# Int32 codes turned into 8 bit floats by transfers that GpSimd issues, with a float ring of 14 groups

## The edit

The codes of stage g get slots of their own, 40 of 1 KB a partition, of type `F8`. Their loads have an int32 source and an 8 bit float destination, and are issued by GpSimd instead of SyncE: 40 of them among its low parts of stage m, and 120 in stage g, one ahead of its addition in each of the first 120 pairs. `CODE_SCALE` becomes 1, as the slots hold the code's value. The float groups keep their ring, with 14 slots instead of 24, and SyncE loads only a, m and f.

```diff
 GROUP = 2
-RING = 24
+RING = 14
+CODE_SLOTS = 40
...
-CODE_SCALE = 512.0
+CODE_SCALE = 1.0
...
+        self.code_ring = [ctx.enter_context(nc.sbuf_tensor(f"codes{n}", [P, GROUP, NT], F8)) for n in range(CODE_SLOTS)]
+        self.codes_loaded = [nc.alloc_semaphore(name=f"codes_loaded{n}") for n in range(CODE_SLOTS)]
...
-            dram, _, is_codes = self.streams[owner]
-            dst = self.raw[q % RING][:, :, :]
-            eng.dma_start(dst.bitcast(I32) if is_codes else dst, dram[q - self.first_group[owner], :, :, :])\
+            dram, _ = self.streams[owner]
+            eng.dma_start(self.raw[q % RING][:, :, :], dram[q - self.first_group[owner], :, :, :])\
                .then_inc(self.loaded[q % RING], 16)
...
+    def load_codes(self, eng, dram, p):
+
+        if p >= CODE_SLOTS:
+            eng.wait_ge(self.codes_used, GROUP * (p - CODE_SLOTS + 1))
+        eng.dma_start(self.code_ring[p % CODE_SLOTS][:, :, :], dram[p, :, :, :]).then_inc(self.codes_loaded[p % CODE_SLOTS], 16)
+
+    def wait_codes(self, eng, p):
+        eng.wait_ge(self.codes_loaded[p % CODE_SLOTS], 16 * (p // CODE_SLOTS + 1))
...
-        return self.tile("g", t).bitcast(F8).rearrange("p (n f) -> p n f", f=4)[:, :, 0]
+        return self.code_ring[t // GROUP % CODE_SLOTS][:, t % GROUP, :]
... (stage m, GpSimd)
             for n in range(4, M_TILES):
                 st.low(pool, "m", n)
+                if n < 4 + CODE_SLOTS:
+                    st.load_codes(pool, t["g_stream"], n - 4)
... (stage g, SyncE, GpSimd and TensorE)
-            st.load(sp, "g")
...
             def pair(n, k, p):
+                if p + CODE_SLOTS < PAIRS:
+                    st.load_codes(pool, t["g_stream"], p + CODE_SLOTS)
                 if p in FIRST or p in LAST:
                     return
                 wait_z(pool, p)
...
-                st.wait_loaded(pe, "g", 2 * p)
+                st.wait_codes(pe, p)
```

More of the change, by code:

```diff
@@ L159, in __init__ @@
         self.low_of, self.freed, self.first_group, self.first_float = [], [], {}, {}
-        codes, lows = 0, {False: 0, True: 0}
-        for name, (dram, tiles, is_codes) in streams.items():
+        lows = {False: 0, True: 0}
+        for name, (dram, tiles) in streams.items():
             self.first_group[name], self.first_float[name] = len(self.freed), len(self.low_of)
             for g in range(tiles // GROUP):
[L164 to L172, removed]
+                for t in range(g * GROUP, (g + 1) * GROUP):
+                    by_pool = self.by_pool(name, t)
+                    lows[by_pool] += 1
+                    self.low_of.append((self.lo_done[by_pool], lows[by_pool]))
+                self.freed.append(self.low_of[-GROUP:])
         self.issued = 0
@@ L2047, in perceiver_layer @@
 def perceiver_layer(nc, t, out):
-    streams = {"a": (t["a_stream"], A_TILES, False), "m": (t["m_stream"], M_TILES, False),
-               "g": (t["g_stream"], G_TILES, True), "f": (t["f_stream"], F_TILES, False)}
+    streams = {"a": (t["a_stream"], A_TILES), "m": (t["m_stream"], M_TILES), "f": (t["f_stream"], F_TILES)}
     with ExitStack() as ctx:
```

## What the kernel has to compute

```python
def _dequant_matmul(x, qw, scales):
    w = (qw.astype(jnp.float32) - ZERO) * jnp.repeat(scales, GS, axis=0)   # ZERO = 8, GS = 128
    return x @ w
...
q = _dequant_matmul(hidden_states, qw_q, scales_q)      # 2048 x 4096
k = _dequant_matmul(hidden_states, qw_k, scales_k)      # 2048 x 1024
v = _dequant_matmul(hidden_states, qw_v, scales_v)      # 2048 x 1024
... rope, causal softmax of 32 heads over 8 key heads ...
return _dequant_matmul(ctx, qw_o, scales_o)             # 4096 x 2048
```

## Where the time went without the edit

| | |
|---|---|
| time, median of 3 runs | 515.65 us (515.0 to 515.98) |
| profiled execution, span of its slowest core | 516.4 us |
| spans of the 8 cores in it | 505.9 to 516.4 us |
| busy: PE, DVE, ACT, POOL | 415.7, 422.7, 302.5, 311.8 us |
| bytes moved by DMA | 122.26 MB, mean 237 GB/s |

### Its profile

How to read it: one execution, slowest core, us unless ns; L and a number is a source line. 1 busy time by engine, 2 the same in 40 slices (tenths; PEclk the granted TensorE clock), 3 DMA queues, 4 the chain that set the end, 5 groups by cost and what they waited for, 6 DMA issues and landing times. The chain is left out here.

```text
span 516.4 us, 11314 instructions; the slowest of 8 cores (505.9 to 516.4 us)
## 1 busy us (share of the span) xinstructions
PE 415.7 (81%) x3969; PEld 363.5 (70%) x3969; DVE 422.7 (82%) x999; ACT 302.5 (59%) x896; POOL 311.8 (60%) x260
## 2 busy tenths in 40 slices
PE   2859891777899258997989989788989999759786
PEld 2838681755688258887978878777887887648574
DVE  2877639457855986789999999999999999876996
ACT  0445651447656114766666677677787886454761
POOL 0353006564432515887877887877797899743752
PEclk9969897789887667887668799999999999978989
DMA  7999920157864048999979999989999999990001
GB/s 178 341 343 309 325 87 0 23 154 232 278 218 159 0 106 283 284 342 339 302 269 305 331 316 308 326 284 304 328 321 337 341 312 329 349 329 37 1 0 43
DMA packets 37725, 122.26 MB, mean 237 GB/s; under 512 B 7442, under 2 KB 7954, under 8 KB 37412
## 3 DMA queue, kind: packets, MB, share of 16 engines
q1 hardware_dynamic: 34434, 120.45, 71.7%
q10 hardware_dynamic: 3234, 1.09, 1.0%
HBM read 120.99 MB, written 0.52 MB: 235 GB/s over the span
## 5 line engine op out<-in xcount | busy, mean ns | idle before, releaser
L1704 PE MATMUL g_bank<-g_low_XH,ring 128*128 128x128 f16 x768 | 107.5, 239 | 13.7 <-DVE g_low_acc L1427 12.9
L230 POOL TENSOR_TENSOR WL<-ring,WH 128x512 fp32r<-128x512 f32 x54 | 75.1, 1404 | 68.4 <-ACT WH L221 68.3
L1427 DVE SCALAR_TENSOR_TENSOR g_low_acc<-g_bank,g_low_ST,g_low_acc 128x128 f32<-128x128 f32 x380 | 102.2, 339 | 9.4 <-PE g_bank L1705 7.7
L1705 PE MATMUL g_bank<-g_low_XL,ring 128*128 128x128 f16 x768 | 107.6, 240 | 0.0
L1704 PEld LDWEIGHTS g_bank<-g_low_XH,ring 128*128 128x128 fp8e4 x768 | 82.7, 108 | 19.7 <-issue 16.2
L1705 PEld LDWEIGHTS g_bank<-g_low_XL,ring 128*128 128x128 fp8e4 x768 | 83.4, 109 | 1.5 <-issue 1.3
L221 ACT ACTIVATE WH<-ring 128x512 fp32r<-128x512 f32 x116 | 68.1, 626 | 24.9 <-PE f_bank L247 14.1
L230 DVE TENSOR_TENSOR WL<-ring,WH 128x512 fp32r<-128x512 f32 x62 | 58.2, 968 | 26.4 <-ACT WH L221 26.1
L1378 POOL TENSOR_TENSOR g_low_acc<-g_low_acc,g_z 128x512 f32<-128x512 f32 (+1 forms) x54 | 67.8, 1255 | 13.9 <-ACT g_z L1602 7.0
L1704 PE MATMUL g_bank<-g_CH,ring 128*128 128x128 f16 x512 | 62.1, 219 | 6.4 <-DVE g_low_acc L1427 2.0
L1427 DVE SCALAR_TENSOR_TENSOR g_acc_o<-g_bank,g_low_STO,g_acc_o 128x128 f32<-128x128 f32 x248 | 66.3, 342 | 0.1
(11 more groups left out here) (345 smaller groups left out, 908.9 us busy)
## 6 DMA issues: line engine op xcount, KB each, us to landing
ring<-in_g_stream SPq DMA_DIRECT2D x160, 512.0 KB, 7.5
ring<-in_m_stream SPq DMA_DIRECT2D x26, 512.0 KB, 19.2
ring<-in_f_stream SPq DMA_DIRECT2D x24, 512.0 KB, 18.6
ring<-in_a_stream SPq DMA_DIRECT2D x8, 512.0 KB, 15.4
residual<-in_x SPq DMA_DIRECT2D x4, 256.0 KB, 5.3
early<-in_a_read SPq DMA_DIRECT2D x1, 1024.0 KB, 12.3
early<-in_m_read SPq DMA_DIRECT2D x1, 1024.0 KB, 6.0
early<-in_g_scale_rows SPq DMA_DIRECT2D x1, 768.0 KB, 6.5
```

What stands on the lines that cost most here:

```text
L230: eng.tensor_tensor(self.WL[n % PART_SLOTS][:, :], self.tile(name, t), f32(self.WH[n % PART_SLOTS][:, :]), ALU.subtract).then_inc(self.lo_ ...
L1427: dve.scalar_tensor_tensor(out=dst, in0=src, scalar=scale, in1=dst, op0=ALU.mult, op1=ALU.add)\
L1704: pe.matmul(y, codes[:, c], high, start=True, stop=False)
L1705: mm = pe.matmul(y, codes[:, c], low, start=False, stop=True)
```

## Expected

It took VectorE and DMA to pace stage g, with GpSimd becoming slowest through its added issues: 81 us more over 15 sets, nothing counted in stage m, giving 595 us, range 530 to 650, chance of slower 0.88.

## Timing with the edit

New time over old: 1.110, so slower.

| | before | after |
|---|---|---|
| time, median | 515.82 us (515.0 to 519.93, 4 runs) | 573.44 us (572.36 to 574.4, 4 runs) |
| ratio after / before, 95% interval | | 1.110 (1.104 to 1.116) |
| profiled execution, slowest core | 516.4 us | 572.0 us |
| busy: PE, DVE, ACT, POOL | 415.7, 422.7, 302.5, 311.8 us | 417.2, 436.9, 304.3, 387.7 us |
| next stage starts work (release), median of 8 cores | 184.4 us | 215.7 us |

The last four rows are read from the trace of each core. The release is the first row statistics of VectorE in stage g; the products are the matmuls with codes as weights. So, by these medians, the 57 us come from two places of nearly the same size: 31.7 us before stage g begins, and 30.2 us inside it; 5.5 us come back behind it.

A forecast was written before the change was run, and what follows sets the result against it.

The forecast's parts named there:

- The change takes no work from VectorE, so more slots and a denser code buy close to nothing: Stage g: VectorE, busy 49.8 of 50 us, sets the pace and loads wait for free slots, so almost no gain.
- GpSimd has 0.15 us free in a pair of code tiles, and the issues do not fit: Stage g: GpSimd's additions fill 11.3 of 12.5 us a set, leaving 1.2 us; added issues make it slower than VectorE.
- 0.83 us for an issue, 81 us more in stage g: Stage g: estimated issue price makes a set 18.0 us, 5.4 us more, over 15 sets; 21 us at 0.33, 140 at 1.32.
- In stage m 40 issues just fit, and I count nothing there: Stage m: GpSimd busy 39.6 of 75 us has room for 40 issues; ring of 14 stays ahead; no cost counted.
- The strongest way to the other side: the issue leaves GpSimd at once: Stage g: issue fits the free 0.15 us a pair, VectorE keeps the pace, time 515 us; within 0.2% given chance 0.06.

## Review

### Why the prediction had the right sign and size, but only half of the reason

**The cause.** The kernel went from 515.8 to 573.4 us because the codes' transfers are issued by GpSimd. That costs in two ways. First, the end of stage m now waits until the last of GpSimd's 40 early transfers has landed. The engines' work there ended at 189.0 us on the slowest core, the transfer landed at 215.5 and the next stage began at 218.4 us; in the kernel before the gap was 1.0 us. What waits is GpSimd's DRAIN at the end of the stage, 40.0 us long where it had been 2.1, while SyncE's took 0.1 us with its own loads in flight. With 20 slots for codes in place of 40, whose early transfers land in time, the first product of stage g moved from 223.1 back to 193.2 us (191.4 in the kernel before), and the kernel took 553.3 us against 519.9 for the kernel before beside it. Second, in stage g the 120 issues of 0.567 us make GpSimd the slowest engine: busy 49.2 of 50 us, and the stage takes 274.5 instead of 244.3 us. GpSimd had been busy 204.6 us of the stage, so 39.7 were free, and the issues need 68.1: 28.4 us more than there was, beside 30.2 measured. With GpSimd's additions cut to half and all issues kept, the stage took 234.7 us. With 10 slots of unconverted int32 codes, SyncE as the issuer gave 525.3 us and GpSimd 559.3 us: 34.0 us for the issuer and the moments at which it issues.

**"The change takes no work from VectorE, so more slots and a denser code buy close to nothing": right.** VectorE's sums take 338 ns each after, 339 ns before, TensorE's busy time is 417 us against 416, and no kernel of this study was faster than the one before. What was not seen is that the change adds to VectorE's time: with GpSimd busier, VectorE's busy time in stage g rose from 237.5 to 248.5 us for the same instructions, and fell to 227.0 us when GpSimd's additions were halved.

**"GpSimd has 0.15 us free in a pair of code tiles, and the issues do not fit": the conclusion right, the number too small.** The issues did not fit, and GpSimd was busy 49.2 of 50 us where it had been 40.9. But 0.15 us came from eight full additions and one sum of halves (a merge, 0.77 us) in every set of eight pairs. Of the 160 pairs 6 have no addition, 10 have a half one of 0.73 us, and only 12 of the 20 sets have a merge. The 40.9 of 50 us already said that 0.29 us a pair were free; over the stage it was 39.7 us, 0.25 us a pair.

**"0.83 us for an issue, 81 us more in stage g": mis-sized.** The price was an estimate, the middle between the median and the longest of SyncE's issues. The issue measured 0.567 us at the median and 0.791 at most. With 0.567 the same sum, eight additions each with an issue and one merge, gives 8 x 1.89 + 0.77 = 15.9 us a set, 3.4 us more than 12.5, and 51 us for 15 sets; measured were 30. The rest is the free time that was put too low: with 0.25 us free a pair, 120 pairs give 120 x (0.567 - 0.25) = 38 us. Of the last 8 us, some lie in the last 40 pairs, which issue nothing and let GpSimd catch up, and some in the additions, which took 192.5 us in all instead of 198.5; how much each gives was not worked out.

**"In stage m 40 issues just fit, and I count nothing there": the step that failed.** The issues nearly did fit: the stage's work ended at 186.8 us instead of 183.5 (medians of 8 cores). What was left out is that the stage's end is a barrier, and that what GpSimd has issued must land before it. 66 groups of 512 KB had to pass through stage m, 26 before. (The ring of 14 itself did little harm: with the same ring and the codes issued by SyncE the next stage began 1.9 us later than in the kernel before.) The gap at the stage's end grew from 1.0 to 29.7 us, and the first product of stage g came 31.7 us later, more than half of the loss. The overestimate of 51 us in stage g and this omission, with 5.5 us given back at the end, leave the forecast of 595 us only 22 us from the measured time: it came that near because two errors cancelled. The range of 530 to 650 us was wide enough to hold the time with either error alone, so that it held says little for the account of stage m.

**"The strongest way to the other side: the issue leaves GpSimd at once": did not happen.** The Trainium skill, "DMA: Bandwidth & Descriptors", section "Anatomy of one DMA — SWDGE (gpsimd) path", calls the descriptor generation small and variable. In the trace the whole issue holds GpSimd for 0.567 us, small beside a landing of 6.3 us, and yet 68 us of GpSimd's time in 120 pairs. The Trainium skill, "SBUF — State Buffer", section "A bandwidth-pool intuition that's wrong (but worth ruling out)", has about 620 ns for a transfer from GpSimd alone and about 3100 ns beside a VectorE copy. If that is the time of the issue, the first is near the 567 ns here; of the second nothing is seen, as no issue took over 791 ns although VectorE was busy for 248.5 of 274.5 us in stage g.

### What to carry to other kernels

Before transfers are moved to GpSimd, price them twice: by the time that each issue takes from GpSimd's own work (0.57 us here, where 0.25 us a pair were free), and by where the last one lands when a stage ends in a barrier (2.9 us ahead of the release here, on every core). In this kernel a deep prefetch from GpSimd across a stage's end turned into a wait, one that landed before it did not, and transfers from SyncE crossed. Read an engine's free time from its busy share of the whole stage, not from one pattern of its work. When a sum comes out near the measured total, compare the stages all the same: this one was right to 22 us with a term of 32 us missing.

### What the runs showed of the hardware that was not expected

- The barrier between two stages let transfers of SyncE pass while they were still landing (the next stage began 0.99 us after the last addition, the last of seven loads ended 10 us later), and held 29 us for those of GpSimd. The wait is in the DRAIN of GpSimd at the stage's end: 37.2 to 41.4 us on the 8 cores, ending 2 us past its last transfer; 2.1 us where GpSimd had issued no transfer, and 3.0 us where its transfers had landed long before.
- Conversion from int32 to 8 bit float in a transfer cost nothing that could be seen: 558.7 us with, 559.3 us without, an issue of 567 ns in both.
- VectorE's time went with how busy GpSimd was: 237.5, 248.5 and 227.0 us in stage g for the same instructions, with GpSimd busy for 204.6 of 244.3, 262.3 of 274.5 and 186.0 of 234.7 us. Its sums from PSUM kept their 336 to 340 ns; a product between tiles in SBUF took 1.75, 1.88 and 1.33 us at the median of all cores.
- Ten slots of lead in stage g, some 16 us, are not enough when DMA is at a share of 1.0: in the kernel with 10 slots of int32 codes loaded by SyncE a load landed in 8.9 us at the median and 16.2 at most on core 6, TensorE waited 13.6 us for codes there, and the kernel lost 6.5 us.
- Toward the end of stage g the clock granted to TensorE fell on five cores of the kernel after (0.51 from 480 to 490 us on core 6), and not on the other three (1.00 on the slowest core). On the five the stage's second part took 102.6 to 104.6 us against 96.6, and the rest of the kernel some 69.6 against 77.4: a slow stretch that comes in either place, and hardly moves the end. So part of the 30 us in stage g, and of the 5.5 us that come back behind it, is this stretch.
